# A selective-scan block with a gated expert layer: low parts and rests on GpSimd, x joined in PSUM, a filled head and a reordered last stage

## The chip, the cores and the metric

The kernel runs on one core of one Trainium2 chip. The metric is device time in microseconds (us): before the change the median of three runs is 323.98 (322.43 to 325.31).

## What is computed

Four sequences (batches) of 512 tokens with 128 features go through two residual branches, each behind a layer norm that is modulated by values from a small conditioning vector.

```python
h = layernorm(x) * (1 + ca) + sa
x = x + ga * mamba(h)                # branch 1
h = layernorm(x) * (1 + cb) + sb
x = x + gb * experts(h)              # branch 2

# mamba: xz = h @ W_in; causal depthwise conv of 4 taps, silu; ssm = x_conv @ W_x -> delta_raw, B (16), C (16)
delta = softplus(delta_raw * dt_w + dt_b)                       # 256 channels
for t: hs = exp(delta * A) * hs + (delta * x_conv) * B_t;  y_t = sum_n hs[:, n] * C_t[n]
out = ((y + D * x_conv) * silu(z)) @ W_out

# experts: for each of 8 experts the residual |h - Vg Vg^T h|, softmax of its negative,
# experts above 1/8 and among the best two kept and normed; sum_e w_e (h We_e + be_e) + h Wp + bp
```

Everything is float32. ga and gb are kept away from zero by a sign times max(|.|, 0.25).

## The kernel before

All of it is one program with an instruction list for each engine. A list of pieces, (name, batch), is laid out once by `plan()`; every engine walks through the same list and issues its own part of each piece, so each engine works strictly in the order of the list, and waits on semaphores tie them together. The order has a written head (`HEAD`), 64 steps `("scan", s)` with side work between them, and a written end (`TAIL`). The side work stands at positions in steps: `SETUP`, `FRONT` (branch 1 of batches 1 to 3), `BACK` (branch 2 of batches 0 to 2), `SUM` and `SPREAD`.

One step s is one of 16 states of one batch (16 steps a batch). It has these parts.
- Spread (TensorE): row B_n of the batch is spread over 128 partitions into the one PSUM bank Bps. Steps 0 to 5 take the row in float32 (two passes); later steps take three bfloat16 parts, high, middle and low, in one pass, so they need the low part of the batch (`low`).
- dBx (VectorE, L937): two halves of 256 channels, dx * Bps into Dps.
- dA (ScalarE, L675): the exponential, three steps ahead, in four buffers.
- Scan (VectorE, L980): two scans of 512 tokens into hs, four buffers, so the scan of step s needs the product of step s - 4.
- Product (GpSimd, L558): hs * C, 128x1024, four buffers; in the last two steps VectorE does the second half (L989).
- Sum (TensorE, L1266): identity times product, added up in Yps over the 16 states of a batch.

Side work of branch 1 of the next batch: norm, transposition, input products with the four taps (L1356), the softplus chain (ScalarE and GpSimd: correct, sum, add, delta_x), and the parts of B: ScalarE copies B, C and delta's row from PSUM to `rows` and to the high part, VectorE forms the rest (`vec_rest`, L1048), ScalarE the middle part, GpSimd the low part (L517; for batch 0 it is VectorE). Side work of branch 2 of the batch before: y by z (L1102), the output product (`pe_wout`, L1421), the add to x (`vec_x2`, L1124), norm, the experts' residuals (`pe_ra*`, `pe_rb*`, L1432, squares on ScalarE), ranking and weights w (VectorE, with GpSimd's `count_ties` for batches 0 to 2), eight expert blocks `pe_cJI` (L1466, L1467), their scaling by w on ScalarE (L908), sums on GpSimd (L618 to L645), and the store.

Three PSUM banks G are shared in turn by all side products: the k-th takes bank k mod 3, and TensorE waits until the reader of that bank's last product is done (`bank_plan`). TensorE issues in the order of the list, so what stands behind such a wait waits too.

The experts' projections need M = I - Vg Vg^T: TensorE forms V V^T (`pe_V0`, `pe_V1`, L1401), VectorE subtracts it from the identity (L1092). Around the end, `stay_busy` issues products of zeros.

In the end stage (batch 3) all four tiles of 128 tokens go through branch 2 with nothing beside them but leftovers of batch 2. VectorE adds up eight experts for two tiles (`vec_mix`, L1216), ScalarE scales and TensorE adds (`pe_s2`, `pe_s3`, L1476) for the other two; then gate, add and store by halves. `flag` says whether a second pass for a rare case is needed; it is not run here.

## Time and profile before

| | |
|---|---|
| median of three runs | 323.98 us |
| profiled execution | 325.01 us, span 323.0 us |
| mean granted clock of TensorE in the span | 0.968 |
| scans | step 0 starts at 28.48, step 63 at 281.46 |
| last store begins | 320.2 |

Times in rows are from the start of the span. "Idle before" is time in which the engine stood before an instruction, with the instruction that released it. The granted clock of TensorE is in shares of 2.4 GHz. PEld is the loading of weights, which runs beside the products. A float32 product is two passes, so two instructions.

### The profile page before, as it was taken

The page shows a single profiled execution, that of the slowest core. Times are in us where ns is not written, and L with a number is a line of the kernel's source. Part 1 is how long each engine was busy: PE and PEld are TensorE (multiplying, and loading weights), DVE is VectorE, ACT ScalarE, POOL GpSimd, SP SyncE. Part 2 cuts the span into 40 slices and gives each one's busy share as a digit, 9 for nine tenths or more (in the row PEclk, how much of TensorE's full clock was granted, in tenths as well). Part 3 has the DMA queues.
Part 4 walks back from the last instruction along what each step waited for, and adds up shares of the span by engine and source line. Part 5 has one row for each costly group of instructions (what it writes and reads, how often), then busy time and mean ns, then how long its engine had stood idle before and what let it go on. Part 6 is the DMA issues. An engine that isn't in the chain of part 4 may idle for free.

```text
span 323.0 us, 4130 instructions
## 1 busy us (share of the span) xinstructions
PE 293.1 (91%) x851; PEld 137.5 (43%) x852; DVE 288.9 (89%) x456; ACT 237.8 (74%) x616; POOL 246.5 (76%) x176
## 2 busy tenths in 40 slices
PE   4983999999999999999998989999899999996995
PEld 4530653444433444353444434345434445443454
DVE  3558989999999999999999999999999999936692
ACT  3366628899998997958978999975866975642542
POOL 4004876999999999975999999997699998398000
PEclk9996579999999999999999999999999999998999
DMA  7505102023113222321010432123012121000101
GB/s 216 148 0 166 37 32 65 32 66 101 47 53 104 93 69 71 89 72 65 37 62 33 123 88 56 64 98 101 33 54 77 49 96 51 2 2 0 32 0 37
DMA packets 15000, 21.18 MB, mean 66 GB/s; under 512 B 1655, under 2 KB 6267, under 8 KB 14974
## 3 DMA queue, kind: packets, MB, share of 16 engines
q1 hardware_dynamic: 14678, 20.76, 21.4%
q8 instruction: 8, 0.13, 0.2%
q14 instruction: 18, 0.15, 0.2%
q10 hardware_dynamic: 296, 0.13, 0.2%
HBM read 19.71 MB, written 1.18 MB: 65 GB/s over the span
## 4 chain that ended last, share of the span: by engine, by line
issue 37%; PE 23%; DVE 20%; POOL 16%; ACT 1%; DMA 1%; DVEq 0%; POOLq 0%; ACTq 0%
POOL prod L558 9%; DVE hs L980 7%; DVE Dps L937 5%; PE G L1356 4%; PE G L1432 2%; PE Bps L1276 2%; PE Yps L1266 2%; POOL ew L618 2%; PE G L1342 1%; PE G L1476 1%; PE Yps L1264 1%; PE G L1401 1%; PE G L1467 1%; DMA taps<-in_taps 1%; DVE xn L1013 1%
## 5 line engine op out<-in xcount | busy, mean ns | idle before, releaser
L558 POOL TENSOR_TENSOR prod<-hs,C_sb 128x1024 f32<-128x1024 f32 (+1 forms) x64 | 148.0, 2325 | 21.9 <-DVE hs L980 21.7
L980 DVE TENSOR_TENSOR_SCAN hs<-dA,Dps 128x512 f32<-128x512 f32 x128 | 148.7, 1202 | 0.2
L1266 PE MATMUL Yps<-prod,ident 128*128 128x512 f32 x256 | 120.9, 601 | 2.8 <-POOL prod L558 2.4
L675 ACT ACTIVATE dA<-delta,A 128x511 f32<-128x511 f32 x128 | 83.5, 724 | 3.4 <-DVE delta L1084 2.9
L937 DVE TENSOR_TENSOR Dps<-dx,Bps 128x512 f32<-128x512 f32 x128 | 81.3, 680 | 2.9 <-PE Bps L1276 2.3
L1266 PEld LDWEIGHTS Yps<-prod,ident 128*128 128x128 f32 x256 | 48.2, 193 | 59.1 <-issue 48.3
L908 ACT ACTIVATE ew<-G,w 128x128 f32<-128x128 f32 x104 | 28.3, 431 | 16.4 <-PE G L1467 8.9
L1432 PE MATMUL G<-M,h2T 128*128 128x512 f32 x64 | 31.7, 613 | 0.0
L1356 PE MATMUL G<-hT,Wc 128*128 128x512 f32 (+3 forms) x56 | 27.4, 635 | 0.0
L1467 PE MATMUL G<-W,h2T 128*128 128x512 f32 x52 | 26.6, 591 | 0.0
L1282 PE MATMUL Bps<-bc,selB 96*128 96x512 bf16 x58 | 22.2, 383 | 4.3 <-DVE Dps L937 4.3
L492 POOL TENSOR_TENSOR dlog<-dlog,dw 128x512 f32<-128x512 f32 x7 | 9.3, 1326 | 19.3 <-DVE dlog L492 19.3
L1432 PEld LDWEIGHTS G<-M,h2T 128*128 128x128 f32 x64 | 12.6, 199 | 12.9 <-issue 11.5
L1356 PEld LDWEIGHTS G<-hT,Wc 128*128 128x128 f32 x56 | 11.3, 205 | 14.7 <-issue 14.5
L1282 PEld LDWEIGHTS Bps<-bc,selB 96*128 96x128 bf16 x58 | 5.6, 97 | 27.2 <-DVE Dps L937 19.7
L862 ACT ACTIVATE G<-G 128x128 f32<-128x128 f32 x48 | 12.5, 260 | 6.4 <-PE G L1432 6.4
L618 POOL TENSOR_TENSOR ew<-ew 128x512 f32<-128x512 f32 x12 | 15.7, 1311 | 0.0
L1276 PE MATMUL Bps<-rows,ident 16*128 16x512 f32 x12 | 8.6, 805 | 7.0 <-DVE Dps L937 5.5
L871 ACT ACTIVATE G<-G 128x128 f32<-128x128 f32 x48 | 12.5, 260 | 2.6 <-PE G L1432 2.6
L683 ACT ACTIVATE xn<-x_sb,shift,rstd 128x128 f32<-128x128 f32 x24 | 9.8, 480 | 3.4 <-POOL shift L590 3.4
L1467 PEld LDWEIGHTS G<-W,h2T 128*128 128x128 f32 x52 | 9.9, 191 | 5.5 <-issue 4.3
L922 ACT ACT_TABLE_LOAD x9 | 11.5, 1283 | 0.2
(200 smaller groups left out, 404.6 us busy)
## 6 DMA issues: line engine op xcount, KB each, us to landing
C_sb<-rows_dram SPq DMA_DIRECT2D x64, 256.0 KB, 3.1
x_sb<-in_x SPq DMA_DIRECT2D x4, 256.0 KB, 5.1
out<-x_sb SPq DMA_DIRECT2D x3, 256.0 KB, 2.4
W<-in_W SPq DMA_DIRECT2D x1, 576.0 KB, 6.3
Win<-in_W_in SPq DMA_DIRECT2D x1, 256.0 KB, 3.5
wm<-in_wmod SPq DMA_DIRECT2D x1, 256.0 KB, 3.9
ew<-in_VgT SPq DMA_DIRECT2D x1, 256.0 KB, 5.5
out<-x_sb SPq DMA_DIRECT2D x2, 128.0 KB, 1.8
```

What stands on the lines that cost most here:

```text
L558: pool.tensor_tensor(prod[:, s % NPB, 0:halves], hs[:, s % NHB, 0:halves], C_sb[:, s % NC].unsqueeze(1).to_broadcast([P, halves, T]), ALU. ...
L618: pool.tensor_tensor(ew[:, j, 0:4], ew[:, j, 0:4], ew[:, j, 4:8], ALU.add).then_inc(quad_ready, 1)
L675: act.activation(dA[:, s % ND, h, 1:T], delta[:, q % 2, h, 1:T], ACT.Exp, scale=A[:, h, n:n + 1]).then_inc(dA_half if h == 0 else dA_ready, 1)
L908: act.activation(ew[:, j, 4 * i + e], c[:, e * P:(e + 1) * P], ACT.Identity, scale=w[:, j, 4 * i + e:4 * i + e + 1]).then_inc(ew_some if e ...
L937: vec.tensor_tensor(Dps[:, h], dx[:, q % 2, h], Bps[:, s % NBK], ALU.mult).then_inc(dBx_ready, 1)
L980: vec.tensor_tensor_scan(hs[:, s % NHB, h], dA[:, s % ND, h], Dps[:, h], 0.0, ALU.mult, ALU.add).then_inc(scan_done, 1)
L1266: mm = pe.matmul(Yps[:, h], ident[:, :], prod[:, s % NPB, h], start=False, stop=(n == NS - 1))
L1276: pe.matmul(Bps[:, s % NBK], ident[0:NS, n:n + 1].to_broadcast([NS, P]), rows[0:NS, :], start=True, stop=True).then_inc(Bps_done, 1)
L1282: pe.matmul(Bps[:, s % NBK], selB[0:NR, n:n + 1].to_broadcast([NR, P]), bc[:, q % 2], start=True, stop=True).then_inc(Bps_done, 1)
L1356: mm = pe.matmul(g[:, i:], Wc[:, KC - 1 - i, h * P:(h + 1) * P], hT[:, q % 2, 0:T - i], start=(i == 0), stop=(i == KC - 1))
L1432: pe.matmul(g[:, :], h2T[:, q, j * P:(j + 1) * P], M[:, 4 * i:4 * i + 4].rearrange("p e i -> p (e i)"), start=True, stop=True).then_inc(ra ...
L1467: pe.matmul(c, h2T[:, q % NB, j * P:(j + 1) * P], W9[:, i * T:(i + 1) * T], start=False, stop=True).then_inc(c_done, 1)
```

## The change

- **Head.** V's products come in the head, behind the small products for the modulation; they now form M whole, identity by identity plus (-V) by V, GpSimd having negated V (negV, in the last tile of ew), and ScalarE copies M out. After spread 0, twelve products of zeros (`FILL`) go to Yps, then spread 1. The copies of the rest of the modulation move ahead of the softplus sums. silu(z) of batch 0 moves up to step 0.
- **Low parts and rests.** All four rests and all four low parts are on GpSimd. The rest is now computed from `rows` in SBUF, so the bank of `pe_ssm` is free after the high part is copied.
- **x joins in PSUM.** For batches 0 to 2 the output product adds identity by x; ScalarE copies the sum back to x_sb (`act_x2`); VectorE's add goes.
- **End stage.** The output product goes to Bps and Dps; nine fillers behind it instead of six before and six behind; two of the four normalisations go to ScalarE, with VectorE forming their shift; the mix covers three tiles; one tile is left for ScalarE and TensorE; its store goes first, then that of the three, then the flag.
- **Positions.** SETUP, FRONT, BACK, SUM and SPREAD get new values, most of them by one to three steps. In the list, the low part of batch 0 moves from step 1 to step 4, that of batch 1 from step 7 to 12, of batch 2 from 21 to 24, of batch 3 from 40 to 41. All ranking of batch 2 moves from steps 60 and 61 to step 62, and the list from there is given under the diff.

```diff
-    ("vec_w1", 0), ("soft_correct1", 0), ("act_ln1", 0), ("soft_sum0", 0), ("soft_sum1", 0), ("soft_add0", 0), ("delta_x0", 0),
-    ("soft_add1", 0), ("delta_x1", 0), ("first", 0), ("mod_rest", 0)
+    ("vec_w1", 0), ("soft_correct1", 0), ("act_ln1", 0), ("mod_rest", 0), ("soft_sum0", 0), ("soft_sum1", 0), ("soft_add0", 0), ("delta_x0", 0),
+    ("soft_add1", 0), ("delta_x1", 0), ("first", 0)
...
 TAIL = [
-    "vec_y0", "vec_y1", 6, "pe_wout", "vec_x2", "act_rstd2", 6, "norm2", "pe_xT2", "act_h2T",
+    "vec_y0", "vec_y1", "pe_wout", "vec_x2", 9, "act_rstd2", "norm2", "pe_xT2", "act_h2T",
...
-    "pe_c10", "pe_c11", "pe_c20", "pe_c21", "vec_gate2", "vec_any", "act_c20", "act_c21", "vec_mix",
-    "pe_c30", "pe_c31", "act_c30", "act_c31", "pe_s2", "pe_any", "vec_half0", "sp_half0", "vec_flag", "pe_s3",
-    "vec_half1", "sp_half1"
+    "pe_c10", "pe_c11", "pe_c20", "pe_c21", "pe_c30", "vec_gate2", "vec_any", "act_c30", "vec_mix",
+    "pe_c31", "act_c31", "pe_any", "pe_s3", "vec_half1", "sp_half1", "vec_half0", "sp_half0", "vec_flag"
...
+FILL = 12
...
-                ("pe_ssm", q): (rest_ready, q + 1), ("pe_raw", q): (softin_ready, 2 * q + 2),
+                ("pe_ssm", q): (hi_ready, q + 1), ("pe_raw", q): (softin_ready, 2 * q + 2),
...
+            pool.wait_ge(v_in, 16)
+            pool.tensor_tensor(negV, V, part_of["neg"][0:RV, 0:1].unsqueeze(2).to_broadcast([RV, NE, P]), ALU.mult).then_inc(negV_ready, 1)
...
-                elif name == "vec_low" and q > 0:
+                elif name == "vec_low":
                     low(pool, q)
+                elif name == "vec_rest":
+                    pool.wait_ge(hi_ready, q + 1)
+                    pool.wait_ge(rows_ready, q + 1)
+                    if q > 0:
+                        pool.wait_ge(low_ready, q)
+                        pool.wait_ge(mid_ready, 2 * q)
+                    pool.tensor_tensor(rest[:, :], rows[0:2 * NBC, :], bc[0:2 * NBC, q % 2], ALU.subtract).then_inc(rest_ready, 1)
...
+                elif name in ("act_V0", "act_V1"):
+                    i = int(name[-1])
+                    act.wait_ge(V_done, i + 1)
+                    act.copy(M[:, 4 * i:4 * i + 4].rearrange("p e i -> p (e i)"), G[g[0]][:, :]).then_inc(M_ready, 1)
...
+                elif name == "act_x2":
+                    act.wait_ge(wout_done, q + 1)
+                    act.wait_ge(stats_ready[0], NT * (q + 1))
+                    act.copy(x_sb[:, q].rearrange("p j o -> p (j o)"), G[banks[("pe_wout", q)][0]][:, :]
+                             ).then_inc(x2_ready, 1)
...
+                        j = 2 * i + 1
+                        act.wait_ge(last_shift, i + 1)
+                        act.wait_ge(rstd_ready[1], q + i + 1)
+                        act.wait_ge(xT2_done, q)
+                        act.activation(xn[:, 1, j], x_sb[:, q, j], ACT.Identity, scale=rstd[:, 1, j:j + 1],
+                                       bias=shift[:, 1, j:j + 1]).then_inc(xn_ready[1], 1)
...
                     for e in range(NE):
-                        for j in range(2):
+                        for j in range(3):
...
                 elif name == "first":
-                    for s in range(B_AHEAD):
-                        spread_B(s)
+                    spread_B(0)
+                    pe.wait_ge(mod_ready, 4)
+                    stay_busy(FILL, Yps[:, 0])
+                    spread_B(1)
...
-                    pe.wait_ge(v_in, 16)
+                    pe.wait_ge(negV_ready, 1)
                     for e in range(4):
-                        mm = pe.matmul(g[:, e * P:(e + 1) * P], V[:, 4 * i + e], V[:, 4 * i + e], start=True, stop=True)
+                        pe.matmul(g[:, e * P:(e + 1) * P], ident[:, :], ident[:, :], start=True, stop=False)
+                        mm = pe.matmul(g[:, e * P:(e + 1) * P], negV[:, 4 * i + e], V[:, 4 * i + e], start=False, stop=True)
...
-                                at = g[:, j * P:(j + 1) * P] if j < 2 else Dps[:, 0, (j - 2) * P:(j - 1) * P]
+                                at = (Bps if j < 2 else Dps)[:, 0, j % 2 * P:(j % 2 + 1) * P]
...
-                            mm = pe.matmul(g[:, j * P:(j + 1) * P], y2[:, h, j * P:(j + 1) * P], Wog[:, q, h],
-                                           start=(h == 0), stop=(h == NH - 1))
+                            pe.matmul(g[:, j * P:(j + 1) * P], y2[:, h, j * P:(j + 1) * P], Wog[:, q, h],
+                                      start=(h == 0), stop=False)
+                        mm = pe.matmul(g[:, j * P:(j + 1) * P], ident[:, :], x_sb[:, q, j], start=False, stop=True)
...
-                    pe.wait_ge(mix_ready, 2 * NE)
+                    pe.wait_ge(mix_ready, 3 * NE - 2)
```

What follows is the order of the pieces in the last steps, before and after (batch 2's expert blocks, the last sums, the start of batch 3's end stage).

```
before  62: nsum 61, act_c00, act_c01, pe_c10, pe_c11, act_c10, act_c11
        63: pe_c20, pe_c21, act_c20, act_c21, sum0..2, nsum 62, nsum 63, pe_c30, pe_c31, act_c30, act_c31,
            sum3, sum_s, sum_b, sum_g, sum_x, vec_y0, vec_y1, 6 fillers, pe_wout, vec_x2
after   62: sq_ra2, nsum 60, pe_c00, pe_c01, sq_ra3, vec_ranka, act_sqrt, vec_gate1, act_gexp, pe_c10, nsum 61,
            count_ties, vec_rankb, vec_gate2, act_c00, pe_c11
        63: pe_c20, pe_c21, pe_c30, pe_c31, act_c01, act_c10, sum0, act_c11, act_c20, act_c21, pe_base, sum1,
            act_c30, sum2, nsum 62, nsum 63, act_c31, act_base, sum3, ..., vec_y0, vec_y1, pe_wout, vec_x2, 9 fillers
```

## Rows read from the trace of the kernel before

**Rows 1.** The page, part 1: busy us, share of the span, instructions

```profile
PE 293.1 (91%) x851; PEld 137.5 (43%) x852; DVE 288.9 (89%) x456; ACT 237.8 (74%) x616; POOL 246.5 (76%) x176
```

**Rows 2.** Busy us (instructions) of each engine in two stretches

```profile
60.00:140.00 80.00, 76.96 (x204) 33.29 (x203) 79.47 (x102) 74.35 (x160) 79.23 (x49) 1.00 0.26 76
...
140.00:160.00 20.00, 18.83 (x61) 8.79 (x60) 19.72 (x38) 16.25 (x54) 14.16 (x11) 1.00 0.16 54
```

**Rows 3.** The list of waits: us in total, times, longest

```profile
PEld Bps L1282 <- DVE Dps L937: 19.7, 31, 1.6
...
DVE Dps L937 <- PE Bps L1276: 2.3, 3, 0.8
...
DVE Dps L937 <- PE Bps L1282: 0.2, 1, 0.2
```

**Rows 4.** Groups of VectorE instructions by form: busy us, mean ns, idle before

```profile
L1048 DVE TENSOR_TENSOR rest<-G,bc 64x512 f32<-64x512 f32 x4 | 2.7, 678 | 0.4 <-ACT bc L811 0.4
...
L1124 DVE TENSOR_TENSOR x_sb<-G,x_sb 128x512 f32<-128x512 f32 x3 | 2.0, 681 | 0.0
```

**Rows 5.** Groups of GpSimd instructions by form

```profile
L558 POOL TENSOR_TENSOR prod<-hs,C_sb 128x1024 f32<-128x1024 f32 x62 | 145.5, 2359 | 16.6 <-DVE hs L980 16.4
...
L517 POOL TENSOR_TENSOR bc<-rest,midt 32x512 bf16<-32x512 f32 x3 | 3.4, 1148 | 0.0
```

**Rows 6.** Timeline of GpSimd and VectorE, steps 0 to 2

```profile
31.70 2.35 POOL L558 TENSOR_TENSOR prod<-hs,C_sb 128x1024 f32<-128x1024 f32 x1 [2.57 <-DVE hs L980]
...
39.31 2.38 POOL L601 TENSOR_TENSOR ew<-ew,b9s 32x1152 f32<-32x1152 f32 x1
...
39.36 2.87 DVE L517 TENSOR_TENSOR bc<-rest,midt 32x512 bf16<-32x512 f32 x1
```

**Rows 7.** Timeline before and at scan 16

```profile
89.67 2.49 POOL L527 TENSOR_TENSOR dx<-delta,xconv 128x512 f32<-128x512 f32 x2
...
95.87 2.31 DVE L980 TENSOR_TENSOR_SCAN hs<-dA,Dps 128x512 f32<-128x512 f32 x2
```

**Rows 8.** Timeline of VectorE, steps 46 to 48

```profile
209.97 2.33 DVE L980 TENSOR_TENSOR_SCAN hs<-dA,Dps 128x512 f32<-128x512 f32 x2
...
213.39 2.33 DVE L980 TENSOR_TENSOR_SCAN hs<-dA,Dps 128x512 f32<-128x512 f32 x2
...
220.57 2.35 DVE L1156 TENSOR_TENSOR lt<-r 128x256 f32<-128x256 f32 x1
...
224.91 0.42 DVE L1165 TENSOR_REDUCE rank<-lt 128x32 f32<-128x256 f32 x1 [0.37 <-POOL lt L512]
```

**Rows 9.** Timeline from the weights of batch 2 to the add of batch 3

```profile
277.33 0.19 DVE L1189 TENSOR_TENSOR w<-fw,rsw 128x32 f32<-128x32 f32 x1
...
277.60 6.32 ACT L908 ACTIVATE ew<-G,w 128x128 f32<-128x128 f32 x24 [6.39 <-issue]
...
281.46 2.33 DVE L980 TENSOR_TENSOR_SCAN hs<-dA,Dps 128x512 f32<-128x512 f32 x2
...
284.72 1.96 PE L1266 MATMUL Yps<-prod,ident 128*128 128x512 f32 x4 [0.43 <-DVE prod L989]
...
286.71 1.28 DVE L1102 TENSOR_TENSOR y<-zz,Yps 128x512 f32<-128x512 f32 x2 [2.14 <-PE Yps L1266]
...
288.88 1.24 PE L1289 MATMUL Bps<-blank 128*128 128x512 bf16 x5
...
291.60 0.42 DVE L1114 TENSOR_TENSOR x_sb<-G,x_sb 128x256 f32<-128x256 f32 x1 [3.60 <-PE G L1412]
```

**Rows 10.** Timeline of the end stage, and one stretch (clock before last two columns)

```profile
293.84 3.01 DVE L1013 TENSOR_SCALAR xn<-x_sb,mv,rstd 128x128 f32<-128x128 f32 x4
...
296.30:299.70 3.40, 2.79 (x4) 1.28 (x5) 0.55 (x1) 1.21 (x3) 1.74 (x2) 0.50 0.18 52
...
317.25 2.05 PE L1476 MATMUL G<-ew,ident 128*128 128x128 f32 x16
...
319.80 0.42 DVE L1233 TENSOR_TENSOR x_sb<-acc,x_sb 128x256 f32<-128x256 f32 x1
```

More of the change, by code:

```diff
@@ L287, in scaled @@
             if q == NB - 1:
[L288 to L289 removed]
+                return NE * (NB - 1) + i + 1
+            return NE * (q - 1) + 2 + 2 * j + i + 1
         def turn(q):
@@ L1009, in piece @@
                     vec.wait_ge(xT2_done, q)
-                    for j in range(NT):
-                        if j % 2 == 0:
-                            vec.wait_ge(rstd_ready[1], q + j // 2 + 1)
+                    vec.wait_ge(xn_ready[1], NT * q)
+                    for i in range(2):
+                        j = 2 * i
+                        vec.wait_ge(rstd_ready[1], q + i + 1)
+                        vec.scalar_tensor_tensor(shift[:, 1, j + 1:j + 2], mv[:, 1, j + 1:j + 2, 0], -1.0, rstd[:, 1, j + 1:j + 2],
+                                                 ALU.mult, ALU.mult).then_inc(last_shift, 1)
                         vec.tensor_scalar(xn[:, 1, j], x_sb[:, q, j], mv[:, 1, j, 0:1], rstd[:, 1, j:j + 1],
@@ L1040, in piece @@
                     vec.scalar_tensor_tensor(gcol[:, 2], gcol[:, 1], 0.5, gcol[:, 0], ALU.max, ALU.mult).then_inc(gcol_ready, 1)
-                elif name == "vec_rest":
-                    vec.wait_ge(hi_ready, q + 1)
-                    vec.wait_ge(rows_ready, q + 1)
-                    if q > 0:
-                        vec.wait_ge(low_ready, q)
-                        vec.wait_ge(mid_ready, 2 * q)
-                    vec.tensor_tensor(rest[:, :], G[banks[("pe_ssm", q)][0]][0:2 * NBC, :], bc[0:2 * NBC, q % 2], ALU.subtract
-                                      ).then_inc(rest_ready, 1)
-                elif name == "vec_low" and q == 0:
-                    low(vec, q)
                 elif name in ("vec_pre0", "vec_pre1"):
@@ L1087, in piece @@
                     delta_x(vec, q, int(name[-1]))
-                elif name == "vec_V":
-                    for i in range(2):
-                        b = banks[(f"pe_V{i}", 0)][0]
-                        vec.wait_ge(V_done, i + 1)
-                        vec.tensor_tensor(M[:, 4 * i:4 * i + 4], ident[:, :].unsqueeze(1).to_broadcast([P, 4, P]),
-                                          G[b][:, :].rearrange("p (e i) -> p e i", e=4), ALU.subtract
-                                          ).then_inc(M_ready, 1)
                 elif name in ("vec_y0", "vec_y1"):
@@ L1103, in piece @@
                 elif name == "vec_x2":
-                    g = banks[("pe_wout", q)]
                     if q == NB - 1:
@@ L1111, in piece @@
                             js = slice(2 * i, 2 * i + 2)
-                            summed = (G[g[0]][:, 0:2 * P], Dps[:, 0, 0:2 * P])[i]
+                            summed = (Bps[:, 0, 0:2 * P], Dps[:, 0, 0:2 * P])[i]
                             vec.wait_ge(*((wout_half, 1), (wout_done, q + 1))[i])
@@ L1283, in spread_B, with stay_busy @@
                           stop=True).then_inc(Bps_done, 1)
-            def stay_busy(count):
+            def stay_busy(count, bank):
                 for _ in range(count):
-                    pe.matmul(Bps[:, 0], blank[:, 0:P], blank[:, :], start=True, stop=True)
+                    pe.matmul(bank, blank[:, 0:P], blank[:, :], start=True, stop=True)
             pe.wait_ge(ident_in, 16)
```

121 lines of the change are left out of this document (62 added, 59 removed), and 76 rows, old and new, of tables (BACK, FRONT, HEAD, SETUP).

## The prediction, made before the result was known

> **What bounds the kernel now.** I read the page's busy shares first [rows 1]: TensorE 91%, VectorE 89%, GpSimd 76%, ScalarE 74%. No share is near 100, so the stretches come next [rows 2]: between 60 and 140 us VectorE is busy 79.47 of 80 and GpSimd 79.23; only between 140 and 160 has GpSimd 5.84 to spare, VectorE 0.28. Two engines are full at once, so a microsecond taken off VectorE counts only where GpSimd is not late. The list of waits [rows 3] says that VectorE waited 2.3 us for the first spreads (those in plain rows, steps 0 to 5) and 0.2 for all later ones; TensorE's loads for them waited 19.7 for VectorE. TensorE is the one with room. The timeline of VectorE gives the rhythm: a step without side work takes 213.39 - 209.97 = 3.42 us [rows 8], against about 2.33 us for a product on GpSimd (2359 ns, the next starting before its end) [rows 5]; what fills GpSimd is its side work. From the last scan on (281.46 [rows 9]) the kernel is one serial chain.
>
> The profiled execution took 325.01 us with a span of 323.0, 1.03 above the median of 323.98. I make the sum in the span's time and add the difference to the median, +0.98.
>
> **VectorE's savings.** Four rests (678 ns each, 0.6 from start to start), three adds of x (681 ns) [rows 4], two subtractions for M of the same size, all at 0.6, and the low part of batch 0 at 2.87 [rows 6]: 2.4 + 1.8 + 1.2 + 2.8 = 8.2 us. That 2.87 is odd: the same operation takes GpSimd 1.15 [rows 5], and it ends (42.23) half a microsecond after GpSimd's 2.38 us subtraction, issued just before it, ended (41.69) [rows 6]. So it was held by its neighbour. The page "SBUF — State Buffer" of the Trainium skill (Who interferes with whom) has the rule: a VectorE instruction with two SBUF inputs and a GpSimd instruction that reads SBUF exclude each other, and the second to issue blocks. By that rule all 2.87 comes back; without it a low part is worth only what a rest costs, 0.6, and the saving is 6.0. The trace agrees with the rule.
>
> **GpSimd's new work.** Four rests: not in the trace there; between 1.15 (a low part, 32 partitions, same columns [rows 5]) and 1.25 (half of 2.49 [rows 7]). I take 1.2; the low part is 1.15. The negated V runs before 24 us, where GpSimd waits for the first product at 31.70 [rows 6]; if that cover went it would cost about 2.4.
>
> **Does GpSimd keep up?** I add durations along its new order from 31.70 [rows 6]. Up to the low part of batch 0 stand five products (11.7), one rest (1.2), the cast and two subtractions of the bias (1.1 + 4.8), four Wog products (2.8), shifts (0.8) and the low part (1.15): 23.6, with no gap but 0.1 before product 1, so it ends at about 55.4. Spread 6, the first that needs it, is wanted after scan 5, near 52: VectorE stands about 3.7. On VectorE this stretch loses 4.6 of work and about 1.7 of the 2.3 of waits for TensorE [rows 3], so step 6 starts 2.6 us early instead of 6.3.
> The same again for batch 1, whose low part moves from step 7 to step 12, behind both delta_x. GpSimd from 55.4: products 5 to 12 (18.6), the rest of the bias (5.8), rest 1.2, eight instructions of the softplus chain (10.0), low 1.15: 92.1. Spread 16 then lets step 16 start at 93.7. It started at 95.87 [rows 7]: 2.1 us gained, with VectorE idle another 2.4.
> From there GpSimd catches up by step 28 and again before step 48 (dx of batch 3 at 212.0 against a need at 211.6). The later rests and adds give 0.6 each and no wait is added; before step 50 the gain is 4.2. There all the ranking of batch 1 stands in one step, as now, but y is no longer between the two halves. VectorE waited 0.37 for the tie count behind y's 1.27, and the comparison took 2.35 beside GpSimd's products [rows 8]; without the cover of y, and with product 50 ahead of the count, it waits about 1.6 to 1.9: 1.4 lost. The third add gives 0.6 back. In step 62 the whole ranking of batch 2 stands in one step too: the wait of 1.6 is new, a comparison that took 1.52 beside GpSimd's product, and 0.4 alone, pays most of it. Scan 63 starts 3.1 us early, at 278.4 instead of 281.46 [rows 9].
>
> **TensorE.** The x join adds four 128-column products a batch, 8 passes at 0.11 (the last batch's 16 passes run from 289.96 to 291.75), 2.7 us in three batches. They lie under the 19.7 us of waits [rows 3]; ScalarE's copy (0.58) is hidden by its own slack, 74% busy [rows 1]. I take 0 and keep 5 for the slower end.
>
> **The end of the scan phase, where the order speaks against the change.** Now weights w of batch 2 are ready at 277.52, and the last two sums have only two more expert blocks ahead of them [rows 9]. The new order puts the ranking in step 62, so w is ready exactly when scan 63 starts, S; and blocks c11, c20, c21, c30, c31 and the base product all stand on TensorE ahead of the sums of steps 62 and 63. Three shared banks hold three blocks, so each next one waits for ScalarE to empty one: 6.32 us for 24 copies, 1.05 a block [rows 9]. The base product waits for the sixth: S + 6.4, itself 1.3, then 8 passes of sums at 0.43 (four take 1.96 with their latency [rows 9]): y can start at S + 11.5 instead of S + 5.25 (286.71 - 281.46). With S = 278.4, y starts at 289.9, 3.2 later than now.
> Behind y something returns. Now c30, c31 (2.15) and the fillers (1.24) stand between the last sum and the output product, so the add waits until 291.60. Then nothing does: second y done at 291.2, four passes and 0.4 latency: add at 292.05, 0.45 later than now.
>
> **The tail.** VectorE's four normalisations take 3.01 [rows 10]; two go to ScalarE, which does 480 ns each but interleaved with its own logarithm and exponential. Last transpose 4.3 us after the add instead of 5.3, but the next step waits for ScalarE: -0.6. The squares' product starts in the half clock, 0.50 for 3.4 us [rows 10], three passes long: 1.3. It fell (296.3) after the fillers had ended, with only single transposes between. Now nine fillers instead of six end nearer to the squares' product; I take the clock to hold: -1.3 (bound: 0).
> The mix gets 24 instructions for 16, at 0.26 from start to start: 2.1, and its third waits 0.7 for block c20, so it ends at +2.8. The one remaining sum, 2.05 [rows 10], is queued behind the flag's product, which waits for the 22nd mix. Then one tile and three tiles follow on VectorE, and the last store begins 1.4 later than 320.22 and is half as large again (256 KB land in 2.4, 128 KB in 1.8): +0.3. Together +1.7.
>
> **Sum.** 0.45 - 0.6 - 1.3 + 1.7 = +0.25: span 323.25, against the median 324.2. So of the 8.2 us of VectorE only 3.1 arrive at scan 63, the rest turns into waits for GpSimd; and the 3.1 are given back, with 0.45 more, in the queue ahead of the last sums.
>
> **Head.** The filler: V's products (32 passes of 0.13) end near 26.4, spread 0 by 27.4, just under the first product's 27.7; twelve fillers end near 30. The clock probably stays up instead of 17 us at half. What that gives VectorE is the waits counted above; if the fill fails, the low part of GpSimd still sets step 6, so it costs 0 to 0.8.
>
> **Rivals.**
> (a) GpSimd keeps up: the rests are short or the low parts are not late. For it: GpSimd's spans are rough, and its 5.84 idle us after 140 [rows 2] show that it can catch up. Against it: the sums from 31.70 have no gap. Then S comes 5.1 earlier, and all behind it: 319.1; with a low part of 0.6, 321.3. Chance 0.25.
> (b) The last sums are not held: ScalarE empties banks faster, or w comes a step earlier. Then y comes as soon as the product is there: 6 us less at y, of which 1 is lost in the tail's own work: 319. Chance 0.08; the bank order leaves little room.
> (c) TensorE becomes the bound, slower: it has 2.7 us more, its moved groups (output product, expert blocks) stand ahead of spreads in some twelve steps, and there is one Bps bank. At 0.4 us each (the longest was 0.8 [rows 3]) 5 us: 329. It decides if VectorE waits for Bps in more than six steps after 60 us. Against: now only 0.2 in the whole phase. Chance 0.23.
> (d) The change does not do what it says, the clock falls anyway in head and tail: +1.3 to +2, 325.8, inside the forecast's own range. Chance within it a third.
>
> **How the numbers follow.** Forecast 324.2, chance 0.44 with its own range 321.5 to 327. A measurement of this kernel tells about 1% (320.7 to 327.2) from no change. Faster: 0.25 x 0.85 + 0.08 + a little of the forecast, 0.31. Slower: 0.23 x 0.85 + 0.04, 0.24. Same: 0.45. The range takes in (a), (b) and (c): 318.5 to 329.
>
> **What would show it.** Step 6 starts near 57 with VectorE's wait released by the low part through Bps, and step 16 near 93.7; scan 63 near 278.4; VectorE waits 9 us between the last product and y; the output product follows y at once; the clock is 1.0 at the squares' product; the mix lasts 7 us. Wrong if VectorE's waits in the scan phase stay under 3 us in all (then a), or if y follows scan 63 within 7 us (b).

## The result, and the profile after

The changed kernel takes 332.73 us (median of 4 runs, 332.2 to 334.5) against 323.21 (322.41 to 325.31) of the kernel before on the same chip: a ratio of 1.029, 95% interval 1.023 to 1.036. The prediction said 324.2 and 318.5 to 329; it lies outside. The profiled execution has a span of 332.7, against 323.0. Times here and below are medians of all executions, while ratios and intervals leave out those over 1.5% above the fastest of their kernel; executions of one version differ by up to 7.5 us with the clock (the grouped one below from 324.4, mean granted clock 0.993, to 331.8, at 0.974).

The page of the changed kernel, part 1, to be read beside [rows 1]:

```profile
PE 300.7 (90%) x885; PEld 140.6 (42%) x885; DVE 278.4 (84%) x454; ACT 241.9 (73%) x617; POOL 253.2 (76%) x182
```

VectorE has indeed lost 10.5 us of work (288.9 to 278.4), and the kernel is 9.7 us longer. Its waits for TensorE tell what became of them. The list of waits of the changed kernel (us in total, times, longest), where [rows 3] had 2.3 and 0.2:

```profile
DVE Dps L971 <- PE Bps L1298: 8.9, 4, 4.5
DVE y L1121 <- PE Yps L1282: 8.6, 1, 8.6
DVE Dps L971 <- PE Bps L1292: 8.2, 2, 5.8
```

By step: scan 0 starts at 32.6 instead of 28.5, scan 6 at 63.6 (59.7), scan 16 at 102.2 (95.87, [rows 7]), scan 63, S below, at 285.9 (281.46), y at 297.67 (286.71), the add of x at 300.21 (291.60, all [rows 9]). Against the forecast's own steps the first difference stands in the head. Timeline of TensorE in the changed kernel (start us, us, engine, line, what; x2 is two passes):

```profile
20.31 0.47 PE L1419 MATMUL G<-ident 128*128 128x128 f32 x2
20.71 0.48 PE L1420 MATMUL G<-ew 64*128 64x128 f32 x2
21.12 0.49 PE L1419 MATMUL G<-ident 128*128 128x128 f32 x2
...
28.27 0.79 PE L1419 MATMUL G<-ident 128*128 128x128 f32 x2
28.99 0.79 PE L1420 MATMUL G<-ew 64*128 64x128 f32 x2
29.71 2.07 PE L1292 MATMUL Bps<-rows,ident 16*128 16x512 f32 x2
```

The identity's weights and its moving data have 128 rows, V's 64. Two passes take 0.41 us from start to start, not the 0.26 of the sum, and from about 23 us on 0.72. The stretches of the changed kernel (clock before the last two columns) say why the second price is higher:

```profile
20.30:23.20 2.90, 2.90 (x16) 2.06 (x15) 2.80 (x6) 2.28 (x6) 0.04 (x1) 1.00 0.05 11
23.20:29.80 6.60, 6.60 (x20) 4.58 (x19) 2.76 (x3) 4.49 (x8) 2.91 (x2) 0.50 0.57 197
```

The granted clock fell from 2.4 to 1.2 GHz in the middle of the block that was to hold it, with TensorE shown busy all along, and stayed there for 13.7 us ("half clock" below is this level, 1.2 GHz). So spread 0, queued behind the block, came at 29.71, and VectorE waited 5.8 us; the fillers then ran at half clock and spread 1 cost another 2.4.

### The profile page after: what moved, and what is told of

Its sections match the earlier page's. It is cut to its first block, busy times and chain, and to the rows that moved or that the text cites. A ratio compares the mean times of both kernels' runs of the same rounds, so it can differ in the third digit from the quotient of the medians.

```text
span 332.7 us, 4218 instructions
## 1 busy us (share of the span) xinstructions
PE 300.7 (90%) x885; PEld 140.6 (42%) x885; DVE 278.4 (84%) x454; ACT 241.9 (73%) x617; POOL 253.2 (76%) x182
## 4 chain that ended last, share of the span: by engine, by line
PE 39%; issue 25%; POOL 11%; DVE 11%; ACT 11%; DMA 1%; ACTq 0%; POOLq 0%; DVEq 0%
PE Yps L1282 9%; POOL prod L566 7%; PE G L1374 5%; DVE Dps L971 3%; DVE hs L1014 3%; ACT dA L692 3%; PE G L1452 2%; PE G L1389 2%; PE G L1487 2%; PE Bps L1292 2%; PE Yps L1305 2%; PE G L1420 1%; PE G L1419 1%; PE G L1360 1%; PE Yps L1280 1%
## 5 line engine op out<-in xcount | busy, mean ns | idle before, releaser
L1282 PE MATMUL Yps<-prod,ident 128*128 128x512 f32 x256 | 119.6, 598 | 1.5 <-POOL prod L566 1.4
L692 ACT ACTIVATE dA<-delta,A 128x511 f32<-128x511 f32 x128 | 84.8, 729 | 5.8 <-DVE delta L1110 2.7
L942 ACT ACTIVATE ew<-G,w 128x128 f32<-128x128 f32 x100 | 27.0, 457 | 11.3 <-issue 5.3
L1452 PE MATMUL G<-M,h2T 128*128 128x512 f32 x64 | 30.5, 596 | 1.6 <-issue 1.3
L1374 PE MATMUL G<-hT,Wc 128*128 128x512 f32 (+3 forms) x56 | 25.7, 605 | 0.0
L1452 PEld LDWEIGHTS G<-M,h2T 128*128 128x128 f32 x64 | 11.9, 190 | 14.5 <-issue 13.6
L497 POOL TENSOR_TENSOR dlog<-dlog,dw 128x512 f32<-128x512 f32 x7 | 9.3, 1328 | 10.1 <-DVE dlog L497 10.1
L1121 DVE TENSOR_TENSOR y<-zz,Yps 128x512 f32<-128x512 f32 x8 | 5.1, 680 | 8.6 <-PE Yps L1282 8.6
L708 ACT ACTIVATE lnv<-mv,small 128x4 f32<-128x4 f32 x7 | 2.2, 316 | 13.8 <-DVE mv L989 13.8
```

The lines of the kernel that those rows point to most:

```text
L692: act.activation(dA[:, s % ND, h, 1:T], delta[:, q % 2, h, 1:T], ACT.Exp, scale=A[:, h, n:n + 1]).then_inc(dA_half if h == 0 else dA_ready, 1)
L942: act.activation(ew[:, j, 4 * i + e], c[:, e * P:(e + 1) * P], ACT.Identity, scale=w[:, j, 4 * i + e:4 * i + e + 1]).then_inc(some_done if ...
L1282: mm = pe.matmul(Yps[:, h], ident[:, :], prod[:, s % NPB, h], start=False, stop=(n == NS - 1))
L1374: mm = pe.matmul(g[:, i:], Wc[:, KC - 1 - i, h * P:(h + 1) * P], hT[:, q % 2, 0:T - i], start=(i == 0), stop=(i == KC - 1))
L1452: pe.matmul(g[:, :], h2T[:, q, j * P:(j + 1) * P], M[:, 4 * i:4 * i + 4].rearrange("p e i -> p (e i)"), start=True, stop=True).then_inc(ra ...
```

## Experiments

All are edits of the changed kernel. A "grouped" kernel has in each bank the four identity products first and then the four of V. Medians of the kernel before on the same chips were 322.5 to 324.4. Where a step is in question I compare the schedules of the profiles, one execution of each version, and say where a half clock lies in them.

**The block elsewhere (e1).** `HEAD`: pe_V0, pe_V1 removed; `SETUP`: `+"pe_V0": 0.01, "pe_V1": 0.02`

> The changed kernel with V's products (M's 32 passes) moved behind the head's spreads and fillers, to the start of step 0; all else as changed. In the changed kernel they run from 20.3 to 29.7 us at 0.21 a pass and then 0.36 at half clock, and spread 0 stands behind them: VectorE waits 5.8 us for it. Theory (the queue in the head): scan 0 starts near 28 instead of 32.6, about 4 us of the span come back if they are not taken by the low part of batch 0 behind it; span 328 to 330. Rival (the low part on GpSimd sets step 6 whatever the head does): scan 0 early, but scan 6 stays near 63 and the span near 332.

337.95 us, ratio 1.046 (1.036 to 1.056). Scan 0 started at 27.5, but the block took as long in its new place (10.6 us, from 30.45 to 41.01) and the clock fell to half there too (at 31.9): VectorE waited 9.77 us for spread 2. Ahead of it, with the block gone from the head, TensorE had been at half clock from 25.0 for 3.4 us as well. Theory and rival both counted too little (the median is well above both); the block costs wherever it stands, and its price is its own.

**The block grouped (e2).** The edit, with names shortened and one argument that does not bear on the result left out:

```diff
 for e in range(4):
-    pe.matmul(g[e], ident, ident, start=True, stop=False)
-    mm = pe.matmul(g[e], negV[4*i+e], V[4*i+e], start=False, stop=True)
+    pe.matmul(g[e], ident, ident, start=(e == 0), stop=False)
+for e in range(4):
+    mm = pe.matmul(g[e], negV[4*i+e], V[4*i+e], start=False, stop=(e == 3))
```

> The changed kernel with V's products in another order within a bank: four identity products, then the four with 64 rows, instead of alternating. Theory (each change between weights of 128 and of 64 rows makes TensorE run dry): passes come at 0.11 to 0.13 us, the block ends near 24.5, the clock does not fall at 23.2, scan 0 starts near 28, span 3 to 4 us shorter. Rival (these passes cost 0.2 whatever their order): nothing changes, 332 to 333.

325.7 us, ratio 1.006 (1.001 to 1.010): 7 of the 9.5 us are gone. TensorE in the grouped kernel, its timeline and then the stretch (clock before the last two columns, as in all stretches):

```profile
20.75 1.14 PE L1419 MATMUL G<-ident 128*128 128x128 f32 x8
21.82 1.16 PE L1421 MATMUL G<-ew 64*128 64x128 f32 x8
...
25.08 1.12 PE L1292 MATMUL Bps<-rows,ident 16*128 16x512 f32 x2
```

```profile
20.70:25.10 4.40, 4.40 (x35) 3.92 (x34) 4.26 (x8) 3.01 (x7) 1.49 (x1) 1.00 0.06 15
```

The same 32 passes take 4.3 us instead of 9.4, at full clock. Scan 0 starts at 27.1, scan 6 at 56.5, scan 16 at 93.7, scan 63 at 277.2.

How much of the 9.4 is the alternation and how much the clock? The run e3 (its edit stands far behind the head, see below) settles it: its head is that of the changed kernel, alternating, but the clock held through the block.

```profile
28.71 0.49 PE L1420 MATMUL G<-ew 64*128 64x128 f32 x2
29.12 1.12 PE L1292 MATMUL Bps<-rows,ident 16*128 16x512 f32 x2
```

```profile
22.50:29.10 6.60, 6.60 (x34) 4.69 (x33) 5.53 (x8) 3.88 (x9) 2.54 (x2) 1.00 0.30 99
```

From 22.48 to 29.12 the block takes 6.6 us at full clock: 2.3 us more than grouped is the alternation alone, and the half clock adds another 2.8 in the changed kernel. In e3 the clock fell later, at 30.4 and 40.6, and scan 63 still came at 283.4.

**The rows alone (e15).** V and its negative padded with zero rows to 128, the alternation left as it was: `+pool.memset(ew[64:128, 0], 0.0)`, `+pool.memset(ew[64:128, 3], 0.0)`, products over all rows.

> The changed kernel as it is, with the alternation of identity and V, but V and its negative padded with zero rows so that all 32 passes have weights of 128 rows (two memsets on GpSimd, idle there). Theory (the change between weights of 128 and of 64 rows is what costs): passes of 0.13 us, the block ends near 25.1 as in the grouped kernel, the clock stays at 1.0 through it, scan 0 at 27.1. Rival (the alternation itself costs, since each product accumulates onto the region that the one before it is still writing): passes stay at 0.21 or more, scan 0 at 29 or later.

One execution, 326.73 us, span 324.9. TensorE in the padded kernel, timeline and stretch:

```profile
21.73 0.39 PE L1425 MATMUL G<-ew 128*128 128x128 f32 x2
21.95 0.39 PE L1424 MATMUL G<-ident 128*128 128x128 f32 x2
22.18 0.39 PE L1425 MATMUL G<-ew 128*128 128x128 f32 x2
```

```profile
21.40:25.10 3.70, 3.70 (x34) 3.65 (x33) 3.56 (x7) 2.44 (x7) 0.83 (x1) 1.00 0.06 13
```

Two passes in 0.223 us, although each accumulates at once onto the one before it: the alternation is free, the change of row count (of weights and moving data together) is what costs. A pair of passes with a change takes 0.41, without 0.223: 0.19 us a change. The grouped kernel agrees: eight passes and one change take 21.82 - 20.75 = 1.07, eight without would take 0.89, leaving 0.18. The page "TensorEngine Tiling (Array Packing)" of the Trainium skill (Key Properties) says that changing the tiling mode drains the engine. These kernels agree in so far as each change of row count costs a fixed time; none shows the mode or the drain itself.

**Is it GpSimd that sets the scan phase? (e6 to e10)** The grouped kernel waits 4.53 us at step 6 and 2.78 at step 15. Its step 6, GpSimd's low part, the spread that needs it and VectorE:

```profile
53.66 1.14 POOL L522 TENSOR_TENSOR bc<-rest,midt 32x512 bf16<-32x512 f32 x1
54.91 0.38 PE L1298 MATMUL Bps<-bc,selB 96*128 96x512 bf16 x1 [1.33 <-issue]
55.32 1.29 DVE L971 TENSOR_TENSOR Dps<-dx,Bps 128x512 f32<-128x512 f32 x2 [4.53 <-PE Bps L1298]
```

e6: `"act_mid": 4.01` to `0.76`, `"vec_low": 4.02` to `0.77`, `"pe_x1": 3.82` to `4.10`. e7: `"pe_ssm": -3.05` to `-2.80`. e8: both, with rests and low parts of batches 0 and 1 on VectorE. e9: `HEAD = [+("split_b0", 0), ("split_b1", 0), ("split_b2", 0), ...`, the same three taken out of `SETUP`, and their two waits for products with them. e10: e9 and both moves of TensorE's blocks.

> Grouped V products, the low part of batch 0 on GpSimd right after product 0 instead of after product 4, and batch 1's product x1 behind spread 6 instead of ahead of it. Both theories: the wait of 4.5 us for spread 6 goes, step 6 starts near 52.3 instead of 56.5. Theory (GpSimd's sum of work up to the low part of batch 1 sets step 16: its work from 38.66 to 91.5 has no gap, and the moved low part only fills an idle 0.8): step 16 starts at 92.9 to 93.7, scan 63 at 276.4 to 277.2, median 325 to 325.7. Rival (each wait is TensorE's own queue and counts by itself): the 4.2 us stay, step 16 at 89.5, scan 63 at 273, median 321.5.

331.31 us, 326.0 to 333.1. Step 6 came at 53.3, 3.2 early; step 16 at 98.1, later than the theory and the rival had it. The moved low part was too early: it waited for ScalarE's middle part, and GpSimd's whole chain behind it began 3 us later. TensorE idled 3.2 us for the silu of step 15 as well, lost its clock there (at 90.9), and VectorE waited 4.65 us ahead of step 15, so the 98.1 is not GpSimd's alone. GpSimd in e6:

```profile
35.19 1.14 POOL L611 CAST b9s<-ew 96x1152 bf16<-96x1152 f32 x1
39.13 1.15 POOL L522 TENSOR_TENSOR bc<-rest,midt 32x512 bf16<-32x512 f32 x1 [2.80 <-ACT midt L852]
```

> Grouped V products, and the products of B and C of batch 2, which wait 2.44 us for ScalarE's silu, stand behind spread 15 instead of ahead of it. Both theories: the wait of 2.8 us for spread 15 goes, step 15 starts near 87.5 instead of 90.3. Theory (GpSimd's low part of batch 1, done at 91.5, sets step 16): step 16 stays at 93.7 within 0.4, scan 63 at 277.2, median at 325.7 within 0.7: the same wait stands one step later. Rival (the wait was the price of the silu): step 16 at 91, scan 63 at 274.5, median 323.

326.72 us, ratio 1.012 (1.007 to 1.016); step 15 at 87.7, step 16 at 93.6. The wait moved one step on, as expected. In e7, GpSimd and VectorE:

```profile
90.73 1.14 POOL L522 TENSOR_TENSOR bc<-rest,midt 32x512 bf16<-32x512 f32 x1
...
92.39 1.29 DVE L971 TENSOR_TENSOR Dps<-dx,Bps 128x512 f32<-128x512 f32 x2 [2.35 <-PE Bps L1298]
```

> Grouped V products; the rests and low parts of batches 0 and 1 back on VectorE (four instructions of 64 or 32 x 512, 1.15 us each on GpSimd, about 0.6 on VectorE), the low part of batch 0 early, x1 behind spread 6 and the products of B and C of batch 2 behind spread 15. Theory (GpSimd's sum sets step 16): 4.6 us less on GpSimd ahead of spread 16, its last product of delta and x done near 86.9, step 16 at 89 to 90, scan 63 at 272.5 to 274, median 321.5 to 322.5. Rival (VectorE gets the four instructions back and is held by GpSimd's reads, 2.87 us for one of them in the kernel before): steps start 2.4 to 6 us later than that, step 16 at 92 or later, median 324.5 or more.

331.51 us, ratio 1.026 (1.017 to 1.035); step 16 at 100.8. The low part of batch 0 now held VectorE itself 3.61 us at step 1, so this run says little of GpSimd's sum. One term can be read: the rest of batch 1 took VectorE 2.22 us (from 73.40) beside a GpSimd product that ended at 75.07, not 0.6. That is the rule of the prediction (the Trainium skill, "SBUF — State Buffer", Who interferes with whom) once more: with `rows` in SBUF a rest has two SBUF inputs.

> Grouped V products, and the splitting of the expert biases on GpSimd (a cast of 1.14 us, two subtractions of 2.37, two casts of 1.14: 8.3 us with their gaps) moved from steps 0, 1 and 5 into GpSimd's idle stretch of the head, 13.2 to 23.6 us. Nothing else moves. Theory (GpSimd's gapless sum of work up to 91.5 sets step 16; TensorE and ScalarE set only what is left): the low part of batch 0 is done before 50; spread 6 now waits for x1 on TensorE alone (ends 53.57), so step 6 starts near 55.2 instead of 56.5; step 15 is still held by the products of B and C of batch 2 and starts near 89; step 16 at 92.4 instead of 93.7; scan 63 near 275.9, median 324.4. Rival (VectorE's head is held by GpSimd's reads, as the low part of the kernel before was for 2.87 us): step 0 starts 2 us or more later than 27.1 and the median is 326 or more.

328.99 us, ratio 1.020 (1.011 to 1.030): the rival's time, not by its mechanism. GpSimd did its splits between 12.31 and 20.7, and VectorE's head was not held (step 0 at 27.7). But the clock was at half for 10.2 us from 30.7, step 6 came at 58.9 (wait 3.28, behind x1), and from there the schedule is the grouped kernel's to 0.1 us: steps 6 to 15 take 33.8 in both, step 15 again waits 2.77. TensorE in e9:

```profile
50.31 7.11 PE L1372 MATMUL G<-hT,Wc 128*128 128x512 f32 x16
57.27 0.38 PE L1296 MATMUL Bps<-bc,selB 96*128 96x512 bf16 x1
```

> As the run beside it (bias splits in the head), and TensorE's two blocks moved behind the spreads they held: x1 of batch 1 behind spread 6, the products of B and C of batch 2 behind spread 15. Theory: with 8.3 us less on GpSimd, these moves now pay, as they did not alone (step 16 at 93.6 with the second, 98.1 with the first and a GpSimd that was held at 36 us): the wait of 4.5 at step 6 becomes one of 2.4 at steps 7 and 8, the one of 2.8 at step 15 goes and does not come back at step 16. Step 16 near 88.8, scan 63 near 272.3, median 321. Rival (TensorE's queue hands each wait on to the next spread): step 16 at 92 or later, median 324 or more.

329.31 us, ratio 1.018 (1.008 to 1.028); step 15 at 90.1, step 16 at 97.8 with a wait of 4.17. The rival holds: spread 16 was now queued behind the products that waited 2.46 for ScalarE's silu (half clock at 90.7) and behind those that waited for its rows. So "GpSimd's sum sets step 16" is true of the order as it stands, but it is not the only cause: with GpSimd relieved, TensorE's queue and ScalarE give such a wait again. ScalarE was busy for 19.56 of the 20 us from 80 to 100 in the grouped kernel, 3.85 of them in three table loads. In the changed kernel, ScalarE and TensorE there:

```profile
88.64 1.28 ACT L956 ACT_TABLE_LOAD   x1
89.93 1.33 ACT L692 ACTIVATE dA<-delta,A 128x511 f32<-128x511 f32 x2
91.28 1.28 ACT L807 ACT_TABLE_LOAD   x1
92.58 1.27 ACT L807 ACTIVATE xconv<-G,small 128x512 f32<-128x512 f32 x2
...
93.99 2.81 PE L1389 MATMUL G<-xconv,Wx 128*97 128x512 f32 x4 [2.46 <-ACT xconv L807]
96.59 0.63 PE L1298 MATMUL Bps<-bc,selB 96*128 96x512 bf16 x1
```

Idle for 2.46 us, TensorE lost its clock as well (half from 94.9 for 3.4 us). The same idle in the grouped kernel (2.44) was followed by no half clock.

**The hold ahead of y (e3, e5, e11, e16, e17).** Timeline of VectorE, then of TensorE, in the changed kernel, to be read beside [rows 9]:

```profile
285.82 0.19 DVE L1204 TENSOR_TENSOR w<-fw,rsw 128x32 f32<-128x32 f32 x1
...
297.67 0.69 DVE L1121 TENSOR_TENSOR y<-zz,Yps 128x512 f32<-128x512 f32 x1 [8.62 <-PE Yps L1282]
```

```profile
287.29 0.39 PE L1486 MATMUL G<-b9s,one 96*128 96x512 bf16 x1 [1.52 <-ACT ew L942]
...
292.69 0.22 PE L1464 MATMUL G<-b9s,one 96*128 96x128 bf16 x1
...
294.03 3.60 PE L1282 MATMUL Yps<-prod,ident 128*128 128x512 f32 x8
```

The order is the forecast's: w, five blocks, the base product, eight passes of sums, y at S + 11.7. e3: the last four blocks (c20 to c31), the base product, their scaling and sums behind the last sums (`+0.9` on their places).

> The changed kernel with the expert blocks c20 to c31 and the base product of batch 2, their scaling and sums, placed behind the sums of steps 62 and 63. Theory (the last two sums are held by bank waits on ScalarE): y starts 6 us after scan 63 instead of 11.7; the output product still waits for those blocks behind the sums, so the add of batch 3 comes 4 to 5 us earlier, span 328 to 329. Rival (the blocks cost TensorE the same wherever they stand): the wait only moves from y to the output product, and the add is not earlier by more than 1 us.

331.6 us, ratio 1.028 (1.019 to 1.037). VectorE's waits in e3:

```profile
DVE x_sb L1132 <- PE Bps L1431: 5.8, 1, 5.8
...
DVE y L1121 <- PE Yps L1282: 3.0, 1, 3.0
```

y came at S + 6.1, the add at S + 13.2: 1.1 us gained of 5.7. The blocks stand then between y and the output product. e5: the old table of the middle and end for batch 2.

> The changed kernel with V's products grouped (four identity products, then four of V, a bank), and beside it the middle and end of batch 2 (squares, ranking, expert blocks, sums) in the order of the kernel before. Theory (the hold at the end comes from the ranking that stands in step 62, so that w is ready only at S, the start of scan 63): w is ready about a step earlier, the blocks are emptied earlier, y starts at S + 5.3 instead of S + 11.7 and the add of x at S + 10.1 as in the kernel before, against S + 14.3 in the grouped kernel (291.53 - 277.2): with S at 277.2 the add at 287.3 and a median near 321.5. Rival (TensorE's own work at the end sets the add, wherever w stands): the add stays at S + 13 or later, and the median within 1 us of 325.7.

335.04 us, ratio 1.035 (1.024 to 1.046): S + 6.9 for y (5.3 in the theory) and S + 10.5 for the add (10.1), but S itself at 288.5, with 4.5 us of waits at y of batch 2 and 6.8 at four spreads, and half clocks at 224.8 and 235.0. e11: ranking, blocks and base product one step up.

> Grouped V products, and in batch 2 the last two squares' sums, the ranking, the expert blocks, the base product and the sums on GpSimd one step earlier each (ranking in step 61 instead of 62), nothing else. Theory (the hold comes from the place of the ranking; the order of the kernel before, tried whole, held y only to S + 6.9 but disturbed steps 48 to 62): w is ready about 3.4 us ahead of S, the blocks end near S + 3, y starts at S + 6 instead of S + 11.7, the add at S + 8.5 instead of S + 14.3; scan 63 within 1.5 us of 277.2; median 320 to 321.5. Rival (TensorE's work after w is the length of the stretch, and VectorE is held earlier instead): S moves back by 3 us or more, median 324 or more.

328.72 us, ratio 1.018 (1.009 to 1.026): S at 280.1, y at S + 12.6 (wait 9.31). The rival: TensorE idled 2.97 us for w, lost its clock at 277.2, and the blocks with twelve passes of sums behind them took as long. e16: squares' products up, and from the base product on the old places; e17: e16 with the end of e4.

> Grouped V products; y, the output product, x and the normalisation of batch 2 stay where the change put them, its squares' products move 0.4 to 2.8 steps up, and from the base product on (ranking, expert blocks, sums) they stand as in the kernel before: ranking in steps 60 and 61, base product ahead of it, four expert blocks in step 62, two behind the last sum. Theory (hold and scan phase are separate: the hold comes from the blocks, base product and w that all stand behind step 62): scan 63 at 276 to 279, y 5.2 us behind it, the add 8.8 behind it as with the whole old order (S + 8.8), against 14.3: the add near 286.5, median 320.5 to 322. Rival (the squares' products moved up hold the spreads of steps 56 to 60, as with the earlier tries: each gave the time back before scan 63): scan 63 at 281 or later, median 325 or more.

> As the run beside it, with the three-tile half, its store and the flag ahead of the one-tile half at the end. Theory: 2 us less, as the same edit gave in the changed kernel (2.0) and in the old order (2.9 of the medians): 318.5 to 320, the first version faster than the kernel before by about 1%. Rival (the gain there was noise between runs of 2 to 3 us): within 0.7 us of the run beside it.

329.63 us, ratio 1.017 (1.012 to 1.023), and 326.75, ratio 1.012 (1.007 to 1.016). In e17, TensorE and VectorE:

```profile
272.68 0.39 PE L1288 MATMUL Bps<-bc,selB 96*128 96x512 bf16 x1 [2.70 <-DVE Dps L961]
272.90 7.01 PE L1272 MATMUL Yps<-prod,ident 128*128 128x512 f32 x12
...
287.70 1.28 DVE L1111 TENSOR_TENSOR y<-zz,Yps 128x512 f32<-128x512 f32 x2 [5.49 <-PE Yps L1272]
```

S at 279.1, y at S + 8.6, add at S + 12.2: behind an idle of 2.70 the clock fell again (273.2) and twelve passes took 7.0 us. Both miss their theory by 3 us or more at the add; e17 gains 0.2 us there on the grouped kernel. e16 started from a head at half clock for 13.7 us, so the difference of the two is not the last edit's alone.

**New operations, old order (e13, e14).** All order tables of the scan phase as in the kernel before, e14 with the end of e4.

> The new operations in the old order: grouped V products, fillers, rests and low parts on GpSimd, x joined through TensorE, but all order tables of the scan phase (where fronts, backs, sums and spreads of every batch stand) as in the kernel before; the head, the set-up of step 0 to 5 and the tail after the last y stay as in the changed kernel. Theory (the order is what turns the savings into waits; the operations are sound): scan 63 starts 2 to 4 us ahead of the grouped kernel's 277.2, near 274.5, y at S + 5.3 to S + 6, the add of x at S + 10, against S + 14.3: the add near 284.5, median 318 to 320. Rival (the new operations do not fit the old order: GpSimd, with 4.8 us more, is late for low parts and delta): waits of more than 6 us in steps 6 to 32, scan 63 at 280 or later, median 324 or more.

> As e13, and at the end the half of three tiles, its store and the flag ahead of the half of one tile. Theory: 1.5 to 2 us less than e13, as the same edit gave in the changed kernel (2.0 us of span). Rival (the end is set by the engines' own last instructions, 3.7 us of TensorE behind the last product in some profiles): less than 0.7 us.

336.04 us, ratio 1.037 (1.029 to 1.045), and 333.14, ratio 1.024 (1.012 to 1.035). The rival, and worse: S at 292.4 in e13, with 23.9 us at half clock ahead of it, and 289.4 in e14, with 10.2. VectorE's waits in e13:

```profile
DVE stats L981 <- ACT x_sb L748: 8.6, 2, 4.6
DVE Dps L969 <- PE Bps L1296: 7.5, 5, 3.5
```

The first is a wait that I had not thought of: with x joined in PSUM, VectorE's statistics need ScalarE's copy, and in the old order that copy stands behind others. "0, hidden by ScalarE's slack" held only for the order that came with it. Behind S the old order does give y at S + 5.2 and the add at S + 8.8 (e14: 5.3 and 8.9). From the add to the end e13 took 33.1 us and e14 32.9, so the 2.9 us between their medians are mostly not the edit of the end.

**The end (e4) and the fillers (e12).** e4: `"vec_half0", "sp_half0", "vec_flag"` ahead of `"vec_half1", "sp_half1"`. e12: `FILL = 12` to `0`, grouped.

> The changed kernel with the three-tile half, its store and the flag ahead of the one-tile half. Theory: the three tiles run while TensorE still adds the last tile, so the last add ends 1.1 us earlier (326.9 against 328.0), and the flag is known before the last store lands: the end of the program comes 1 us after it lands instead of 2.5, because TensorE's branch, which took 3.7 us from 328.6 in the changed kernel, is no longer last; together 2 to 2.5 us less, span 330.3. Rival (the branch takes its time from the store or the fetch, not from the flag): only 1.1 us less.

331.51 us, ratio 1.021 (1.011 to 1.031); span 330.7 against 332.7 with the same half clocks in both profiles and the add within 0.1 us: 2.0 us. In the changed kernel the flag comes last (its cast at 327.92), and the records of the program's end show TensorE's branch on it taking 3.70 us, to 332.3; the other engines' took 0.07 or less. In e4 the same branch took 3.68 but began at 326.4, beside the rest. In the kernel before it took 0.38 and in twelve edited versions 0.45 to 0.47 (e2, e3, e5, e8 to e11, e13 to e17); in e1, e6, e7 and e12 it took 3.7 to 3.9. What decides between 0.4 and 3.7 stays open.

> Grouped V products without the twelve fillers of the head. Theory (the products of V alone keep the clock at 1.0, the fillers bring nothing): scan 0 at 27.1, step 2 at 37.2, no half clock between 20 and 45, median within 1 us of 325.7. Rival (the fillers hold the clock through the first scan): half clock from about 26 to 30 us on for some 3 to 17 us as in the kernel before, steps 1 to 5 held by slow spreads and sums for up to 2.3 us as there, step 6 still at 56.5 because GpSimd sets it.

328.08 us, ratio 1.014 (1.002 to 1.027); half clock from 27.7 for 6.8 us, a wait of 0.86 for spread 1, and step 6 at 56.6 against 56.5. The rival, as far as this profile goes: without fillers the clock fell, and by step 6 nothing of it is left. With the fillers it held in the profile of e2, but it fell behind them, at 31.7, in e7, and for 13.7 us at 33.3 in e16, whose heads are the same. Over all executions the mean clock without fillers was 0.959 to 0.985, in e2 0.988 or more in seven of ten. So the fillers seem to help, and do not secure the clock.

## Why the prediction missed

**The step that failed: the head.** "V's products (32 passes of 0.13) end near 26.4, spread 0 by 27.4": the prediction names no row for the 0.13. It fits a block without changes of row count, such as the one of the kernel before, at half clock there, and at full clock the grouped block (4.3 us for 32 passes):

```profile
32.35 3.78 PE L1401 MATMUL G<-ew 64*128 64x128 f32 x16
```

In the changed kernel the passes took 0.21 and then 0.36 each, ended at 29.7, and the clock fell within them. I gave a failed fill "0 to 0.8". Between the two profiles grouping the block moved S by 8.7 us, from 285.9 to 277.2; forecast was 278.4. A part of it is the clock, which grouping does not secure: e16, grouped, with 13.7 us at half clock in the head, had S at 284.6, and e17, with the same head at full clock, at 279.1. Rival (d) named the clock and priced it at 1.3 to 2; nothing in it had the block itself slow.

**A step left out: step 15.** There VectorE waits 2.8 us in the grouped kernel and 3.9 in the changed one, behind TensorE behind ScalarE's silu. It was not in the sum. In the grouped kernel it is hidden, since GpSimd's low part holds step 16 anyway; in the changed kernel, with a half clock behind it, step 16 is 8.43 us behind the grouped kernel's, where step 6 was 7.05 behind: 1.4 us more.

**The end: mis-sized by 1.3 us.** From the add to the end 31.2 was forecast, 32.5 measured. The term left out is TensorE's branch, exposed by the flag in last place: it ends at 332.3, 1.5 us behind the branch of the last other engine (330.8). In e9, e10, e11 and e15, which have the same end and a short branch, the stretch took 30.8 to 30.9.

**Held, as the grouped kernel shows them free of the head:** step 6 at 56.5 (57), low part ending at 54.8 (55.4), step 16 at 93.7 (93.7), GpSimd's rest 1.14 (1.2), each ranking's wait 1.55 (1.6 and 1.9), S at 277.2 (278.4), y at S + 11.7 (11.5), the add at 291.53 (292.05). The output product took 0.4 longer behind y (2.54 for 2.15): TensorE began 0.87 after it. In the changed kernel the clock did hold at the squares' product, and the mix lasted 7.0 (7). In the grouped kernel, with the same nine fillers, it did not hold: TensorE's squares there and in the changed kernel, the grouped kernel's last sum, and a stretch of the grouped kernel:

```profile
296.16 8.80 PE L1453 MATMUL G<-M,h2T 128*128 128x512 f32 x16 [0.17 <-issue]
...
304.83 7.11 PE L1452 MATMUL G<-M,h2T 128*128 128x512 f32 x16 [0.17 <-issue]
...
317.25 3.54 PE L1497 MATMUL G<-ew,ident 128*128 128x128 f32 x16
```

```profile
297.06:300.47 3.41, 3.41 (x5) 1.33 (x4) 1.37 (x2) 1.19 (x2) 0.00 (x0) 0.50 0.00 0
```

So "I take the clock to hold: -1.3" came true in one of these two profiles and not in the other; the squares took 1.7 us longer without it, and the last sum, 3.54 us, was slowed in the same way (2.05 in the kernel before, [rows 10]).

Step 6's cause is only half right: x1 on TensorE ended 1.2 us before the low part and would have held the step almost as long (e9).

**Of the rivals**, (a) and (b) did not happen. (c), TensorE as the bound, has the sign, not the size (329 against 332.7) and not the mechanism: its own sign, waits for Bps in more than six steps after 60 us, did not come. There were four such waits, two of them 4.53 and 3.89; what was slow was a block in the head, and the clock with it. The miss of 8.5 us (332.73 - 324.2) is 9.45 in the span of the profiled execution, which lay above the median: 7.5 at S, 0.2 and 0.4 at y and the add, 1.3 at the end.

Why is even the grouped kernel not faster than the one before? It is 4.3 us ahead at S, with 7.7 us of waits for spreads; the hold ahead of y takes all of it, as forecast: the add comes at 291.53, against 291.60. From there its profile takes 34.0 us, against 31.4 before, with two half clocks of 3.4 us (at 297.1 and 317.6) where the kernel before has one. No try gave the hold back without paying at S or with the clock: e17, e11, e5 and e13 all have ratios whose interval lies above 1. None of the seventeen versions beat it.

## What to carry to other kernels

Price a matmul pass with the weights that stand before it: a row count that alternated between 128 and 64 cost 0.19 us at every change here, while grouping, or padding with zero rows, cost next to nothing. Do not count on a block of products to keep TensorE's clock because the profile shows it busy: in three of four profiles with the alternating block the clock fell inside it. And when one engine's relief turns into waits, look for who else is full at the same place before moving work: here GpSimd, TensorE's queue and ScalarE's tables stood one behind the other at steps 6 and 15, and taking one away moved the wait by at most a few steps.

## What the runs showed of the hardware

- A change between 128-row and 64-row operands: 0.19 us at 2.4 GHz (after, e2, e15); at 1.2 GHz two passes with one change took 0.72 (after).
- The granted clock fell inside such a block though TensorE counts as 100% busy there (after, e1, e4), in e1 in another place of the kernel; in e3 it held through it. In no profile did it fall inside the same 32 passes grouped or padded.
- An idle of TensorE was followed by a half clock of 3.4 us in some profiles and not in others, and its length alone does not tell which: at step 15 an idle of 2.43 to 2.46 us was followed by one in after, e1, e4, e10 and e15, and not in e2, e3, e5, e9, e11, e12, e16 and e17. With each of the ten longer idles of the scan phase (2.70 to 4.80 us, in e5, e6, e8, e11, e13, e14, e16 and e17) the clock fell, during it or shortly behind it.
- TensorE's branch at the end of the program took 0.38 to 0.47 us in thirteen profiles and 3.7 to 3.9 in six.
